# Autoencoder kernel: moving x, y and w in parts of 4096 columns instead of 2048

## The chip, the cores and the metric

One Trainium2 chip, one core of it. The metric is the device time of one execution in microseconds (us); the number compared is the median over runs. Lower is better.

## The reference

`x` is 1024 x 10202 (float32), `w` is 10202 x 32, `b` has 32 entries, and the output has the shape of `x`:

```python
h = jax.nn.sigmoid(x @ w + b)
y_pred = jax.nn.sigmoid(h @ w.T)
```

The kernel must read all 41.8 MB of `x` and write all 41.8 MB of `y`; `w` adds 1.3 MB.

## The kernel before

The 1024 rows are eight tiles of 128 rows, and the columns are five chunks of 2048 (`CHUNK`); the last chunk has 2010 real columns and is padded with zeros. A chunk holds 16 blocks of 128 columns (`CHUNK_BLOCKS`), and a block is not 128 neighbours: block m is every 16th column of the chunk, beginning with m. Four blocks are one round (`ROUND`), so a chunk has 4 rounds and a tile has 20.

SyncE loads (`load`, L113 to L117): one DMA for each tile and chunk, 128 rows of 8192 bytes. `x_sb` has 2 x 5 slots, so two tiles fit. The first ten loads are issued at once behind the load of `w` (L124 to L128); after that, `tile_step` of SyncE (L119) issues the load of chunk c of tile t + 2 once the four rounds of chunk c of tile t are turned.

TensorE does three things for each chunk. `turn` (L269) transposes the chunk's 16 blocks into PSUM, four at a time (L282), where it reads every 16th column of `x_sb`; it waits for the chunk's load (L272). `add` (L286) multiplies the turned blocks with `w` into four quarter sums (L290), and `add_quarters` (L296) adds the quarters. `decode` (L301) multiplies `h` with `w_cols`, the turned `w`, into four PSUM banks (L309). Its order is written out in `chunk_step` (L313): decoding is a tile behind turning, and the last two chunks of a tile are decoded two tiles behind.

VectorE copies each turned round to SBUF (L230), copies the quarters, and turns `w` once at the start (`w_columns`, L238 to L241).

ScalarE applies the sigmoid to the four banks in two halves (`probs`, L168, L176) into `y_sb`, which has 2 x 5 slots like `x_sb`, and issues one DMA for each tile and chunk (`store`, L161 to L166). The store of a chunk is issued between the two halves of the chunk behind it. Before it writes a slot, `probs` waits until the store of two tiles before out of that slot has landed (L171). After the last chunk it issues the last store itself (L220). SyncE waits for all stores at the end (L132, L133).

The rows of a DMA that is issued on SyncE or ScalarE are spread over the 16 DMA engines of the core, and each engine closes its share with a packet of 4 bytes that counts up the semaphore.

Of the kernel before, what the change touches and what calls it, by code (L numbers as in the profile page):

```python
# [3 lines left out]


def rec_autoencoder(nc: bass.Bass, x: bass.AP, w: bass.AP, b: bass.AP, y: bass.AP):

# [7 lines left out]
    ACT = mybir.ActivationFunctionType  # L17

    ROWS, V = x.shape
    D = w.shape[1]  # L20
# [18 lines left out]
    x_tiles = x.rearrange("(t p) v -> t p v", p=P)  # L39
    y_tiles = y.rearrange("(t p) v -> t p v", p=P)  # L40

    def chunk_cols(c):
        return slice(c * CHUNK, min(V, (c + 1) * CHUNK))

    ctx = ExitStack()
    with ctx:
# [6 lines left out]
        def sem(name):  # L53
# [36 lines left out]
        probs_ready = sem("probs_ready")  # L90
        stored = [sem(f"stored{i}") for i in range(2 * CHUNKS)]

        last = (CHUNKS - 1) * CHUNK
        rows_each = CHUNK_BLOCKS
        whole = (V - last) // rows_each
        spread = whole // 16 * 16
        left = V - last - whole * rows_each
        w_loads = [(w_sb[:, 0:CHUNKS - 1, :, :].rearrange("p c m d -> p c (m d)"),
                    w[0:last, :].rearrange("(c p m) d -> p c (m d)", p=P, m=rows_each))]
        w_end_loads = [  # L100
            (w_sb[0:spread, CHUNKS - 1, :, :].rearrange("p m d -> p (m d)"),
             w[last:last + spread * rows_each, :].rearrange("(p m) d -> p (m d)", m=rows_each)),
# [8 lines left out]
        @block.sync  # L111
        def _(sp):
            def load(t, parity, c):  # L113
                cols = chunk_cols(c)
                slot = parity * CHUNKS + c
                sp.dma_start(x_sb[:, slot, 0:cols.stop - cols.start],
                             x_tiles[t, :, cols]).then_inc(x_loaded[slot], 16)  # L117

            def tile_step(t, parity):  # L119
                for c in range(CHUNKS):  # L120
                    sp.wait_ge(round_turned, ROUNDS * t + (c + 1) * CHUNK_ROUNDS)
                    load(t + 2, parity, c)

            for to, rows in w_loads:  # L124
                sp.dma_start(to, rows).then_inc(w_loaded, 16)  # L125
            for t in range(2):
                for c in range(CHUNKS):
                    load(t, t, c)  # L128
            with sp.Fori(0, (TILES - 2) // 2) as i:
                for e in range(2):  # L130
                    tile_step(2 * i + e, e)
            for slot in range(2 * CHUNKS):  # L132
                sp.wait_ge(stored[slot], 16 * TILES // 2)  # L133

        @block.gpsimd
        def _(pool):
# [22 lines left out]
        @block.scalar  # L159
        def _(act):  # L160
            def store(t, parity, c):  # L161
                cols = chunk_cols(c)
                slot = parity * CHUNKS + c
                act.wait_ge(probs_ready, EVACS * (CHUNKS * t + c + 1))
                act.dma_start(y_tiles[t, :, cols],  # L165
                              y_sb[:, slot, 0:cols.stop - cols.start]).then_inc(stored[slot], 16)  # L166

            def probs(t, parity, c, uses, logits=logit_ps):  # L168
                slot = parity * CHUNKS + c
                if uses is not None:  # L170
                    act.wait_ge(stored[slot], 16 * uses)  # L171
                act.wait_ge(logits_ready, CHUNKS * t + c + 1)
                half = CHUNK // EVACS
                for e in range(EVACS):
                    at = slice(e * half, (e + 1) * half)
                    nc.scalar.activation(y_sb[:, slot, at], logits[:, at], ACT.Sigmoid).then_inc(probs_ready, 1)  # L176
                    if e == 0 and (uses is not None or c or parity):

                        if c:
                            store(t, parity, c - 1)  # L180
                        else:
                            store(t - 1, 1 - parity, CHUNKS - 1)

            def hidden(t, parity):
                act.wait_ge(sum_ready, t + 1)  # L185
                nc.scalar.activation(h_sb[:, parity, :], sum_ps[:, P:2 * P], ACT.Sigmoid,  # L186
                                     bias=bias[:, 0:1]).then_inc(h_ready, 1)

            def tile_step(t, parity, late_uses, uses):
                for c in range(CHUNKS):  # L190
                    if c == 1:
                        hidden(t - 1, 1 - parity)
                    if c < LATE:
                        probs(t - 2, parity, CHUNKS - LATE + c, late_uses)
                    else:
                        probs(t - 1, 1 - parity, c - LATE, uses)

            act.wait_ge(w_padded, 1)
            for to, rows in w_end_loads:
                act.dma_start(to, rows).then_inc(w_end_loaded, 16)  # L200
            for g in range(G):
                act.dma_start(bias[g * D:(g + 1) * D, 0:1], b.rearrange("(d o) -> d o", o=1)).then_inc(bias_loaded, 16)
            act.wait_ge(consts_ready, 1)
            nc.scalar.activation(warm[0:1, 0:1], ident[0:1, 0:1], ACT.Sigmoid)  # L204
            act.wait_ge(bias_loaded, 16 * G)
            hidden(0, 0)
            for c in range(CHUNKS - LATE):
                probs(0, 0, c, None)
            tile_step(2, 0, None, None)
            tile_step(3, 1, None, 1)  # L210
            with act.Fori(0, (TILES - 4) // 2) as i:  # L211
                tile_step(2 * i + 4, 0, i + 1, i + 1)
                tile_step(2 * i + 5, 1, i + 1, i + 2)
            last = (TILES - 1) % 2
            hidden(TILES - 1, last)
            probs(TILES - 2, 1 - last, CHUNKS - 2, TILES // 2 - 1)
            probs(TILES - 2, 1 - last, CHUNKS - 1, TILES // 2 - 1, work_ps)
            for c in range(CHUNKS):
                probs(TILES - 1, last, c, TILES // 2 - 1, work_ps if c % 2 else logit_ps)
            store(TILES - 1, last, CHUNKS - 1)  # L220

        @block.vector
        def _(dve):
            def copy_round(t, parity, r, reuse):
                slot = (parity * ROUNDS + r) % TURNED
                bank = turn_ps[r % TURN_BANKS]
                dve.wait_ge(round_turned, ROUNDS * t + r + 1)
                if reuse:
                    dve.wait_ge(round_summed, ROUNDS * t + r + 1 - TURNED)  # L229
                nc.vector.tensor_copy(turned[:, slot, :], bank[:, :]).then_inc(round_copied, 1)  # L230

            def copy_quarters(t, first):
                dve.wait_ge(round_summed, ROUNDS * (t + 1))
                if not first:
                    dve.wait_ge(sum_ready, t)
                nc.vector.tensor_copy(quarters[:, :], sum_ps[:, 0:P]).then_inc(quarters_copied, 1)  # L236

            def w_columns(first, stop):  # L238

                nc.vector.transpose(w_cols[:, first:stop, :].rearrange("k c (i m) -> k c m i", m=CHUNK_BLOCKS),  # L240
                                    w_sb[:, first:stop, :, :]).then_inc(w_cols_ready, stop - first)  # L241

            def tile_step(t, parity, reuse_from, first):
                for r in range(ROUNDS):
                    copy_round(t, parity, r, r >= reuse_from)
                    if r == CHUNK_ROUNDS - 1:
                        copy_quarters(t - 1, first)

            for r in range(ROUNDS):
                copy_round(0, 0, r, r >= TURNED)  # L250
                if r == 3 * CHUNK_ROUNDS - 1:
                    dve.wait_ge(w_loaded, 16 * len(w_loads))
                    w_columns(0, 2)
            for r in range(ROUNDS):
                copy_round(1, 1, r, True)
                if r == CHUNK_ROUNDS - 1:
                    copy_quarters(0, True)
                    w_columns(2, 4)
                if r == 3 * CHUNK_ROUNDS - 1:
                    dve.wait_ge(w_end_loaded, 16 * len(w_end_loads))  # L260
                    w_columns(4, 5)
            with dve.Fori(0, (TILES - 2) // 2) as i:
                for e in range(2):
                    tile_step(2 * i + 2 + e, e, 0, False)
            copy_quarters(TILES - 1, False)

        @block.tensor
        def _(pe):
            def turn(t, parity, use, c, started):  # L269

                slot = parity * CHUNKS + c
                pe.wait_ge(x_loaded[slot], 16 * use)  # L272
                for r in range(c * CHUNK_ROUNDS, (c + 1) * CHUNK_ROUNDS):
                    bank = turn_ps[r % TURN_BANKS]

# [2 lines left out]
                    elif started and r < 2:  # L278
                        pe.wait_ge(round_copied, ROUNDS * t + r - 1)
                    for j in range(ROUND):  # L280
                        m = r % CHUNK_ROUNDS * ROUND + j
                        ins = nc.tensor.transpose(bank[:, j * P:(j + 1) * P], x_sb[:, slot, m::CHUNK_BLOCKS],  # L282
                                                  ident[:, :])
                    ins.then_inc(round_turned, 1)

            def add(t, parity, c):  # L286
# [96 lines left out]
```

## Time and profile before

| | |
|---|---|
| time, median of 3 runs | 213.27 us (213.27 to 213.4) |
| the profiled execution, its own time | 213.52 us |
| its span, first to last instruction | 211.7 us |
| TensorE matmul busy | 174.4 us (82%) |
| VectorE busy | 106.1 us (50%) |
| ScalarE busy | 81.3 us (38%) |
| DMA | 85.06 MB, 402 GB/s over the span |
| issues | 41 on SyncE (one of them w), 40 stores and 7 small ones on ScalarE |

The profiled execution's time is 1.8 us more than its span, which lies around it, and 0.25 us more than the median. A DMA share of 1.00 means that all 16 DMA engines move packets all the time.

### The profile page before, as it was taken

The page shows a single profiled execution, that of the slowest core. Times are in us where ns is not written, and L with a number is a line of the kernel's source. Part 1 is how long each engine was busy: PE and PEld are TensorE (multiplying, and loading weights), DVE is VectorE, ACT ScalarE, POOL GpSimd, SP SyncE. Part 2 cuts the span into 40 slices and gives each one's busy share as a digit, 9 for nine tenths or more (in the row PEclk, how much of TensorE's full clock was granted, in tenths as well). Part 3 has the DMA queues.
Part 4 walks back from the last instruction along what each step waited for, and adds up shares of the span by engine and source line. Part 5 has one row for each costly group of instructions (what it writes and reads, how often), then busy time and mean ns, then how long its engine had stood idle before and what let it go on. Part 6 is the DMA issues. An engine that isn't in the chain of part 4 may idle for free.

```text
span 211.7 us, 5595 instructions
## 1 busy us (share of the span) xinstructions
PE 174.4 (82%) x2256; PEld 126.7 (60%) x2256; DVE 106.1 (50%) x171; ACT 81.3 (38%) x90; POOL 2.9 (1%) x14
## 2 busy tenths in 40 slices
PE   0099896999999999999999999999999998762000
PEld 0098785776777667776777677767776775210000
DVE  0078887865466645665566546664567454000000
ACT  1100000333734363535353535443554355698000
POOL 5000000000000000000000000000000000000000
PEclk9999999999999999999999999999999999999555
DMA  6999999999999999999999999999999999999960
GB/s 194 365 406 425 419 424 421 420 415 426 426 422 422 426 426 421 423 421 424 430 423 423 431 424 423 428 428 422 427 431 423 422 422 416 417 413 419 419 280 23
DMA packets 12408, 85.06 MB, mean 402 GB/s; under 512 B 1518, under 2 KB 1519, under 8 KB 4204
## 3 DMA queue, kind: packets, MB, share of 16 engines
q1 hardware_dynamic: 6288, 42.84, 49.0%
q10 hardware_dynamic: 6108, 42.05, 47.7%
q8 instruction: 9, 0.15, 0.3%
q14 instruction: 3, 0.02, 0.0%
HBM read 43.09 MB, written 41.79 MB: 401 GB/s over the span
## 4 chain that ended last, share of the span: by engine, by line
PE 76%; ACT 5%; issue 4%; DMA 4%; DVE 2%; ACTq 0%; SPq 0%; DVEq 0%
PE work_ps L282 40%; PE work_ps L290 18%; PE logit_ps L309 17%; ACT y_sb L176 5%; DMA x_sb<-in_r_x_dram 4%; DVE turned L230 1%; PE work_ps L298 1%; DVE w_cols L240 1%; ACTq L165 0%; SPq L125 0%; ACT h_sb L186 0%; DVEq L229 0%; ACTq L211 0%; DVE quarters L236 0%; ACTq L185 0%
## 5 line engine op out<-in xcount | busy, mean ns | idle before, releaser
L230 DVE COPY turned<-work_ps 128x512 f32<-128x512 f32 x160 | 99.4, 682 | 70.5 <-PE work_ps L282 70.5
L282 PEld LDWEIGHTS work_ps<-ident,x_sb 128*128 128x128 f32 x640 | 79.8, 196 | 38.6 <-issue 32.5
L282 PE MATMUL work_ps<-ident,x_sb 128*128 128x128 f32 x640 | 91.2, 292 | 12.5 <-DMA x_sb<-in_r_x_dram 10.5
L176 ACT ACTIVATE y_sb<-logit_ps 128x1024 f32<-128x1024 f32 x74 | 72.1, 1029 | 75.9 <-PE logit_ps L309 75.9
L309 PE MATMUL logit_ps<-w_cols,h_sb 32*128 32x512 f32 x296 | 42.2, 639 | 3.1 <-ACT y_sb L176 3.1
L290 PE MATMUL work_ps<-turned,w_sb 128*32 128x128 f32 x1280 | 43.2, 276 | 0.5 <-ACT h_sb L186 0.5
L290 PEld LDWEIGHTS work_ps<-turned,w_sb 128*32 128x32 f32 x1280 | 32.5, 109 | 9.9 <-ACT h_sb L186 5.3
L309 PEld LDWEIGHTS logit_ps<-w_cols,h_sb 32*128 32x128 f32 x296 | 11.6, 182 | 11.9 <-issue 6.8
L186 ACT ACTIVATE h_sb<-work_ps,bias 128x128 f32<-128x128 f32 x8 | 2.9, 368 | 33.1 <-PE work_ps L298 33.1
L176 ACT ACTIVATE y_sb<-work_ps 128x1024 f32<-128x1024 f32 x6 | 6.0, 1089 | 0.0
L309 PE MATMUL work_ps<-w_cols,h_sb 32*128 32x512 f32 x24 | 3.4, 638 | 1.8 <-ACT y_sb L176 1.3
L240 DVE STREAM_TRANSPOSE w_cols<-w_sb 128x1024 f32<-128x1024 f32 (+1 forms) x3 | 4.9, 1624 | 0.0
L236 DVE COPY quarters<-work_ps 128x128 f32<-128x128 f32 x8 | 2.3, 292 | 2.8 <-PE work_ps L290 2.1
L298 PE MATMUL work_ps<-quarters,same_d 128*128 128x128 f32 x16 | 3.2, 281 | 0.0
L309 PEld LDWEIGHTS work_ps<-w_cols,h_sb 32*128 32x128 f32 x24 | 1.0, 182 | 3.7 <-ACT y_sb L176 2.9
L204 ACT ACT_TABLE_LOAD x1 | 1.3, 1283 | 4.6 <-issue 4.6
L298 PEld LDWEIGHTS work_ps<-quarters,same_d 128*128 128x128 f32 x16 | 2.4, 192 | 0.8 <-issue 0.8
L153 POOL TENSOR_SCALAR_AFFINE_SELECT same_d<-same_d 128x128 f32<-128x128 f32 x4 | 1.2, 309 | 0.6
L144 POOL MEMSET w_sb<- 128x512 f32 x1 | 0.5, 526 | 0.3 <-POOLq L372 0.3
L148 POOL TENSOR_SCALAR_AFFINE_SELECT ident<-ident 128x128 f32<-128x128 f32 x1 | 0.3, 293 | 0.2 <-POOL ident L147 0.2
L146 POOL MEMSET x_sb<- 128x38 f32 x2 | 0.3, 131 | 0.1
L204 ACT ACTIVATE warm<-ident 1x1 f32<-1x1 f32 x1 | 0.2, 202 | 0.0
(6 smaller groups left out, 0.8 us busy)
## 6 DMA issues: line engine op xcount, KB each, us to landing
x_sb<-in_r_x_dram SPq DMA_DIRECT2D x32, 1024.0 KB, 23.1
out_dram<-y_sb ACTq DMA_DIRECT2D x32, 1024.0 KB, 16.5
x_sb<-in_r_x_dram SPq DMA_DIRECT2D x8, 1005.0 KB, 26.1
out_dram<-y_sb ACTq DMA_DIRECT2D x8, 1005.0 KB, 16.2
w_sb<-in_L_rec_w_dram SPq DMA_DIRECT2D x1, 1024.0 KB, 5.9
w_sb<-in_L_rec_w_dram ACTq DMA_DIRECT2D x1, 224.0 KB
bias<-in_L_rec_b_dram ACTq DMA_DIRECT2D x4, 0.1 KB, 8.0
w_sb<-in_L_rec_w_dram ACTq DMA_DIRECT2D x1, 26.0 KB
```

Source lines behind the costliest of these rows:

```text
L144: nc.gpsimd.memset(w_sb[:, CHUNKS - 1, :, :], 0.0).then_inc(w_padded, 1)
L153: ins = nc.gpsimd.affine_select(out=v, in_=v, compare_op=ALU.not_equal, fill=1.0, base=-g * D, pattern=[[0, G], [-1, D]], channel_multipli ...
L176: nc.scalar.activation(y_sb[:, slot, at], logits[:, at], ACT.Sigmoid).then_inc(probs_ready, 1)
L186: nc.scalar.activation(h_sb[:, parity, :], sum_ps[:, P:2 * P], ACT.Sigmoid, bias=bias[:, 0:1]).then_inc(h_ready, 1)
L204: nc.scalar.activation(warm[0:1, 0:1], ident[0:1, 0:1], ACT.Sigmoid)
L230: nc.vector.tensor_copy(turned[:, slot, :], bank[:, :]).then_inc(round_copied, 1)
L236: nc.vector.tensor_copy(quarters[:, :], sum_ps[:, 0:P]).then_inc(quarters_copied, 1)
L240: nc.vector.transpose(w_cols[:, first:stop, :].rearrange("k c (i m) -> k c m i", m=CHUNK_BLOCKS), w_sb[:, first:stop, :, :]).then_inc(w_co ...
L282: ins = nc.tensor.transpose(bank[:, j * P:(j + 1) * P], x_sb[:, slot, m::CHUNK_BLOCKS], ident[:, :])
L290: ins = nc.tensor.matmul(sum_ps[j * D:(j + 1) * D, 0:P], w_sb[:, c, r % CHUNK_ROUNDS * ROUND + j, :], turned[:, (parity * ROUNDS + r) % TU ...
L298: nc.tensor.matmul(sum_ps[:, P:2 * P], same_d[:, :], quarters[:, :], start=True, stop=True).then_inc(sum_ready, 1)
L309: ins = nc.tensor.matmul(logits[:, g * BANK:(g + 1) * BANK], h_sb[at, parity, :], w_cols[at, c, :], start=True, stop=True)
```

## The change

Two neighbouring chunks of a tile form one part of 4096 columns, 16384 bytes a row; chunk 4 is a part by itself, 2010 columns as before. Loads and stores move parts: three loads and three stores for each tile in place of five. A block of a part of 4096 columns is every 32nd column of it. The work of the engines still goes chunk by chunk: an even chunk has the blocks 0 to 15 of its part, an odd chunk the blocks 16 to 31.

- The load of a part waits for the turning of both its chunks, and `turn` waits only at an even chunk, for the whole part.
- The store of a part is issued behind its odd chunk (for chunk 4, as before), and `probs` waits for an older store only at an even chunk.
- `w` is laid out to match: 2 x 4096 bytes for each partition in place of 4 x 2048. `w_columns` writes with a step of 32 columns, and a chunk's logits of one bank are 512 neighbouring columns of `y`; so one half of `probs` writes two runs of 512 columns, 1024 apart, in place of 1024 neighbours.

```diff
-    def chunk_cols(c):
-        return slice(c * CHUNK, min(V, (c + 1) * CHUNK))
+    def part_cols(c):
+        return slice((c - c % 2) * CHUNK, min(V, (c - c % 2 + 2) * CHUNK))
+
+    def part_chunks(c):
+        return 1 if c == CHUNKS - 1 else 2
...
+        def part_of(buf, parity, c):
+            first = parity * CHUNKS + c - c % 2
+            return buf[:, first:first + part_chunks(c), :].rearrange("p a b -> p (a b)")
...
-        w_loads = [(w_sb[:, 0:CHUNKS - 1, :, :].rearrange("p c m d -> p c (m d)"),
-                    w[0:last, :].rearrange("(c p m) d -> p c (m d)", p=P, m=rows_each))]
+        w_loads = [(w_sb[:, 0:CHUNKS - 1, :, :].rearrange("p (a c) m d -> p a (c m d)", c=2),
+                    w[0:last, :].rearrange("(a p m) d -> p a (m d)", p=P, m=2 * rows_each))]
...
             def load(t, parity, c):
-                cols = chunk_cols(c)
-                slot = parity * CHUNKS + c
-                sp.dma_start(x_sb[:, slot, 0:cols.stop - cols.start],
-                             x_tiles[t, :, cols]).then_inc(x_loaded[slot], 16)
+                cols = part_cols(c)
+                sp.dma_start(part_of(x_sb, parity, c)[:, 0:cols.stop - cols.start],
+                             x_tiles[t, :, cols]).then_inc(x_loaded[parity * CHUNKS + c], 16)
 
             def tile_step(t, parity):
-                for c in range(CHUNKS):
-                    sp.wait_ge(round_turned, ROUNDS * t + (c + 1) * CHUNK_ROUNDS)
+                for c in range(0, CHUNKS, 2):
+                    sp.wait_ge(round_turned, ROUNDS * t + (c + part_chunks(c)) * CHUNK_ROUNDS)
                     load(t + 2, parity, c)
...
             def store(t, parity, c):
-                cols = chunk_cols(c)
-                slot = parity * CHUNKS + c
-                act.wait_ge(probs_ready, EVACS * (CHUNKS * t + c + 1))
-                act.dma_start(y_tiles[t, :, cols],
-                              y_sb[:, slot, 0:cols.stop - cols.start]).then_inc(stored[slot], 16)
+                if c % 2 or c == CHUNKS - 1:
+                    cols = part_cols(c)
+                    act.wait_ge(probs_ready, EVACS * (CHUNKS * t + c + 1))
+                    act.dma_start(y_tiles[t, :, cols], part_of(y_sb, parity, c)[:, 0:cols.stop - cols.start]
+                                  ).then_inc(stored[parity * CHUNKS + c - c % 2], 16)
 
             def probs(t, parity, c, uses, logits=logit_ps):
-                slot = parity * CHUNKS + c
-                if uses is not None:
-                    act.wait_ge(stored[slot], 16 * uses)
+                if uses is not None and c % 2 == 0:
+                    act.wait_ge(stored[parity * CHUNKS + c], 16 * uses)
                 act.wait_ge(logits_ready, CHUNKS * t + c + 1)
-                half = CHUNK // EVACS
+                cols = part_of(y_sb, parity, c).rearrange("p (g a v) -> p a g v", g=G, v=BANK)[:, c % 2, :, :]
+                per = G // EVACS
                 for e in range(EVACS):
-                    at = slice(e * half, (e + 1) * half)
-                    nc.scalar.activation(y_sb[:, slot, at], logits[:, at], ACT.Sigmoid).then_inc(probs_ready, 1)
+                    nc.scalar.activation(cols[:, e * per:(e + 1) * per, :],
+                                         logits[:, e * per * BANK:(e + 1) * per * BANK].rearrange(
+                                             "p (g v) -> p g v", v=BANK),
+                                         ACT.Sigmoid).then_inc(probs_ready, 1)
...
-                nc.vector.transpose(w_cols[:, first:stop, :].rearrange("k c (i m) -> k c m i", m=CHUNK_BLOCKS),
-                                    w_sb[:, first:stop, :, :]).then_inc(w_cols_ready, stop - first)
+                nc.vector.transpose(w_cols[:, first:stop, :].rearrange("k c v -> k (c v)").rearrange(
+                                        "k (i m) -> k m i", i=D),
+                                    w_sb[:, first:stop, :, :].rearrange("p c m d -> p (c m) d")
+                                    ).then_inc(w_cols_ready, stop - first)
...
-                slot = parity * CHUNKS + c
-                pe.wait_ge(x_loaded[slot], 16 * use)
+                if c % 2 == 0:
+                    pe.wait_ge(x_loaded[parity * CHUNKS + c], 16 * use)
+                blocks = part_of(x_sb, parity, c).rearrange("r (p m) -> r m p", p=P)
...
-                        m = r % CHUNK_ROUNDS * ROUND + j
-                        ins = nc.tensor.transpose(bank[:, j * P:(j + 1) * P], x_sb[:, slot, m::CHUNK_BLOCKS],
-                                                  ident[:, :])
+                        m = (c % 2 * CHUNK_ROUNDS + r % CHUNK_ROUNDS) * ROUND + j
+                        ins = nc.tensor.transpose(bank[:, j * P:(j + 1) * P], blocks[:, m, :], ident[:, :])
```

## Rows read from the trace of the kernel before

**Rows 1.** The page: packets of all DMA queues, and each queue's packets, MB, share.
```profile
DMA packets 12408, 85.06 MB, mean 402 GB/s; under 512 B 1518, under 2 KB 1519, under 8 KB 4204
q1 hardware_dynamic: 6288, 42.84, 49.0%
q10 hardware_dynamic: 6108, 42.05, 47.7%
q8 instruction: 9, 0.15, 0.3%
```

**Rows 2.** Windows: start:end, length, each engine's busy us, granted clock, DMA share, GB/s.
```profile
0.00:5.30 5.30, 0.00 (x0) 0.00 (x0) 0.00 (x0) 0.72 (x1) 2.87 (x14) 1.00 0.60 195
5.30:10.60 5.30, 0.14 (x1) 0.17 (x2) 0.00 (x0) 0.77 (x2) 0.00 (x0) 1.00 1.04 364
10.60:20.00 9.40, 9.40 (x108) 8.82 (x112) 7.25 (x12) 0.00 (x0) 0.00 (x0) 1.00 1.00 412
20.00:40.00 20.00, 17.39 (x266) 14.48 (x254) 17.09 (x25) 0.37 (x1) 0.00 (x0) 1.00 1.01 423
...
160.00:201.00 41.00, 27.42 (x324) 15.89 (x316) 10.30 (x18) 23.25 (x26) 0.00 (x0) 0.93 1.01 419
201.00:204.00 3.00, 0.00 (x0) 0.00 (x0) 0.00 (x0) 0.00 (x0) 0.00 (x0) 0.50 0.95 392
...
206.00:208.00 2.00, 0.00 (x0) 0.00 (x0) 0.00 (x0) 0.00 (x0) 0.00 (x0) 0.50 0.09 37
```

**Rows 3.** DMA queues, 205.5 to 211.7 us: packets, MB, share of 16 engines.
```profile
q10 hardware_dynamic: 27, 0.18, 7.0%
```

**Rows 4.** One line's instructions: L133 of SyncE, then the store issued at 194.9.
```profile
L133 SPq EVENT_SEMAPHORE  x5: 17/28/28, 201.3 to 211.3; - x5
...
DMA to landing us min/median/max: 16.4/16.4/16.4
```

**Rows 5.** DMA queues, 100 to 160 us, loads and stores together.
```profile
DMA packets 3519, 25.58 MB, mean 426 GB/s; under 512 B 386, under 2 KB 386, under 8 KB 929
...
q10 hardware_dynamic: 1762, 12.83, 50.8%
q1 hardware_dynamic: 1756, 12.74, 50.5%
```

**Rows 6.** DMA queues, 10.6 to 14 us: tiny packets only on q10.
```profile
q10 hardware_dynamic: 76, 0.00, 1.3%
```

**Rows 7.** DMA queues, 3 to 4 us: rows of w, 2048 bytes, only.
```profile
q1 hardware_dynamic: 170, 0.35, 103.5%
```

**Rows 8.** DMA queues where only stores run, 172 to 201 us.
```profile
DMA packets 1664, 12.09 MB, mean 417 GB/s; under 512 B 185, under 2 KB 185, under 8 KB 442
...
q10 hardware_dynamic: 1663, 12.07, 101.1%
```

**Rows 9.** One line, L116: the first two loads, issued at 1.3 and 1.8 us.
```profile
DMA to landing us min/median/max: 9.1/10.2/11.4
```

**Rows 10.** One line, L116: the load of tile 7, chunk 3; timeline of its part's turning.
```profile
L116 SPq DMA_DIRECT2D x_sb<-in_r_x_dram x1: 333/333/333, 128.8 to 128.8; - x1
...
DMA to landing us min/median/max: 34.1/34.1/34.1
```
```profile
165.26 0.94 PE L282 MATMUL work_ps<-ident,x_sb 128*128 128x128 f32 x6
```

**Rows 11.** One line, L165: the stores of tile 0, chunk 0, then chunk 1.
```profile
L165 ACTq DMA_DIRECT2D out_dram<-y_sb x1: 373/373/373, 44.7 to 44.7; - x1
```
```profile
L165 ACTq DMA_DIRECT2D out_dram<-y_sb x1: 363/363/363, 48.9 to 48.9; - x1
```

**Rows 12.** One line, L116: the load of tile 4, chunk 1.
```profile
L116 SPq DMA_DIRECT2D x_sb<-in_r_x_dram x1: 333/333/333, 55.5 to 55.5; - x1
```

**Rows 13.** Groups: TensorE on x_sb (step of 16 columns), and on neighbours.
```profile
L282 PE MATMUL work_ps<-ident,x_sb 128*128 128x128 f32 x640 | 91.2, 292 | 12.5 <-DMA x_sb<-in_r_x_dram 10.5 <-DVE turned L230 2.1
...
L298 PE MATMUL work_ps<-quarters,same_d 128*128 128x128 f32 x16 | 3.2, 281 | 0.0
```

More of the change, by code:

```diff
@@ L126, in _ @@
             for t in range(2):
-                for c in range(CHUNKS):
+                for c in range(0, CHUNKS, 2):
                     load(t, t, c)
@@ L131, in _ @@
                     tile_step(2 * i + e, e)
-            for slot in range(2 * CHUNKS):
-                sp.wait_ge(stored[slot], 16 * TILES // 2)
+            for parity in range(2):
+                for c in range(0, CHUNKS, 2):
+                    sp.wait_ge(stored[parity * CHUNKS + c], 16 * TILES // 2)
         @block.gpsimd
```

## The prediction

> **What bounds the kernel now.** I read the page's DMA part first, then windows over the whole span, then the end. The page by itself misleads: TensorE is busy 82% of the span and the chain of waits runs through it. But the queue rows [rows 1] give the two data queues 49.0% and 47.7% of the time of all 16 DMA engines, 96.7% together, and the windows [rows 2] show a DMA share of 1.00 or more from 5.3 us on to 201 us. So the 16 DMA engines work without a gap. TensorE and ScalarE have nothing left to do from 201 us on [rows 2]; what lies behind them is stores that were queued: the last store is issued at 194.9 and lands 16.4 us later, and SyncE's last wait ends at 211.3, 0.4 us ahead of the end of the span [rows 4].
>
> The end has a second feature. In 206 to 208 us the DMA share is 0.09 [rows 2], and 205.5 to 211.7 us holds 27 packets, 7.0% of 16 engines [rows 3]: 0.070 x 6.2 x 16 = 6.9 us of engine time in 6.2 us, so essentially one late engine. That engine, not the mean, ends the kernel, some 5.5 us behind the others. A likely cause is the nine instruction packets: 0.3% of 16 engines' span is 10.2 us, 1.1 us each [rows 1], and five of them on one engine would make that lag (an estimate; the rows don't say which engine).
>
> So the time is: start until packets flow, then the late engine's packets one behind the other. TensorE or ScalarE matters only if it lets the queues run dry.
>
> **The packet's price.** Two queues at once, 100 to 160 us [rows 5]: (50.8% + 50.5%) x 60 x 16 = 972.5 us for 3518 packets, 386 of them tiny. A tiny packet's price comes from a stretch in which q10 carries nothing else [rows 6]: 1.3% x 3.4 x 16 = 0.71 us for 76, or 9.3 ns each. Then the data packets take (972.5 - 3.6) / 3132 = 309.4 ns for 8164 bytes on average. A packet that carries 4 bytes costs 9.3 ns, so I take 9.3 ns as the fixed part of every packet and 300.1 ns as bytes, 27.2 GB/s for each engine. A packet of 16384 bytes is then 9.3 + 602 = 611 ns against 621 for two of 8192.
> Bounds. From above: rows of w of 2048 bytes took 1.035 x 16 / 170 = 97.4 ns [rows 7]; the line through that and 309.4 has a fixed part of 26.4 ns. But this is the start, where the engines are still filling, and I don't take it. From below zero savings: the fixed part stays for every 8 KB, if the hardware cuts a row of 16 KB anyway. A loss per byte can't be excluded either: the only packets of 16 KB in the trace, the instruction packets, took 1.1 us each, but they go to another memory; I take that only as a reason to keep a tail.
> The mixed stretch moves 426 GB/s [rows 5]. The Trainium skill ("DMA: Bandwidth & Descriptors", section "Where 436 GB/s comes from") puts the ceiling at 435 GB/s; by that page no packet size could gain more than about 2% of the stream, and 16384 bytes in 611 ns, 429 GB/s, lies under it.
>
> **The change part by part**, for one engine, which has 8 of the 128 rows of every DMA:
> 1. Data packets of x and y. Before 5 chunks x 8 tiles x 2 directions x 8 rows = 640; after, 3 parts: 384. 256 fewer x 9.3 = 2.38 us.
> 2. Semaphore packets. q1's 6288 packets are 5120 rows of x, 512 of w and 656 = 41 issues x 16 [rows 1], one for each engine and issue. 32 issues fewer x 9.3 ns = 0.30 us.
> 3. w: 32 rows an engine become 16: 0.15 us.
> Sum 2.83 us, all on the path, as that engine has no gap.
> 4. The first load is now two chunks. The first two loads land at 1.3 + 9.1 = 10.4 and 1.8 + 11.4 = 13.2 [rows 9], so TensorE starts at about 13.2 less 0.2 of the savings, some 2.6 us later, and all behind it shifts. Cover: the last store is issued at 194.9 + 2.6 = 197.5 and the late engine is busy until 211.3 - 2.8 = 208.5. Cost 0; without that cover it would be 2.6 us.
> 5. Later stores. The first store goes out with chunk 1: at 48.9 + 2.6 = 51.5 in place of 44.7 [rows 11], 6.8 us later. The loads use the engines alone for that time, so all loads finish about 6.8 us earlier and stores run alone longer. Loads alone move 423 GB/s [rows 2] against 426, 0.7% of 6.8 = 0.05 us lost. Stores alone take (1.011 x 464 - 1.7) / 1478 = 317 ns a packet [rows 8] against 309.4: 22 packets an engine more x 7.6 ns = 0.17 us. Together 0.2 us.
> 6. Later loads, and waits for a whole part. Chunk 2 of tile 7 now waits for chunk 3's bytes: issued 128.8, landed 34.1 later at 162.9, against turning at 165.3 [rows 10], 2.4 us of slack, which becomes over 10 with the shift of 2.6 and the loads' 6.8. Cost 0. Behind a late load stand `turn`, then `add`, `decode` and ScalarE.
> 7. The y slots: a part is free when its odd chunk's store has landed. Stores are up to 6.8 us later in the middle, against queueing that the two-tile buffer covers: no wait of ScalarE on a store is seen now. Cost 0, or the same few us as in 4 if it appears.
> 8. TensorE reads x with a step of 32 columns. Now a transpose with a step of 16 takes 292 ns, one on neighbours 281 [rows 13], 4% apart. I take 0 more; the bound is another 4% of 2.2 us a chunk, 0.1 us, hidden behind the stream. VectorE's turning of w and ScalarE's two runs of 512 are bounded the same way: neither is on the DMA path, and a gain there would be hidden as well.
> Net 2.83 - 0.2 = 2.6 us. The profiled execution goes from 213.52 to 210.9, and the median of 213.27 to 210.7.
>
> **The rivals.**
> A. The row of 16 KB gains less. If it is cut in two, only steps 2 and 3 remain, 0.45 less 0.2: 213.0. Or part of the tiny packet's 9.3 ns is the semaphore write itself, and a data packet's fixed part lies between 0 and 9.3; at a third of the way, 3.1 ns, it is 272 x 3.1 = 0.84, + 0.3 - 0.2 = 0.9 us and 212.3. Nothing in the rows excludes that, as no data packet of another size runs in a steady stretch. The Trainium skill ("DMA: Bandwidth & Descriptors", section "Why small descriptors are slow") tells of a fixed cost of about 3 cycles for each packet, which at the 850 MHz of the page's ceiling is an estimate of 3.5 ns and would give 212.2. The two together 0.17.
> B. A fixed part of 26.4 ns [rows 7]: 272 x 26.4 = 7.2, + 0.3 - 0.2: 206.0. Values between B and the forecast are included. 0.08.
> C. Slower: both queues run dry just behind the first store. By then 20 loads are issued (four tiles, 20.9 MB), w (1.3) and one store of 2.1: 24.3 MB. The windows move 1.0 + 1.9 + 3.9 + 8.5 = 15.3 MB by 40 us [rows 2], and the other 9.0 at 423 GB/s take until 61.3, or 60.6 with the savings. The next load needs chunk 1 of tile 4's buffer free: 55.5 + 2.6 = 58.1 [rows 12], and its bytes come about 1.1 us later. The margin is 1.4 us (the late engine has its lag on top). From there on, each us by which TensorE is later at that point is a us of idle DMA. If the 128-byte step slows a turned chunk by 0.4 us (a fifth), 22 chunks make 8.8 us, 5 to 7 of them dry: 2.83 - 6 gives 216.5. Against it: the 4% of step 8, and TensorE has 3 us a tile in hand, as a tile takes it 5 x 4.3 = 21.5 us and the DMA 10.45 MB / 426 = 24.5. 0.10.
> D. The lag of the late engine changes, for it depends on where instruction packets fall: each is 1.1 us up or down. One more takes the time to 211.8; it widens the range, and with three or more of them it is slower, 0.03.
>
> **How the numbers follow.** Forecast, with one instruction packet either way, 0.62: 209.6 to 211.8. A 0.17, B 0.08, C and D 0.13. A measurement of this kernel can tell about 0.2% (0.4 us) from no change. Faster: 0.62 + 0.08 + most of A (0.11) = 0.81; same 0.07, of A's cut row and small dry gaps; slower 0.12. The range from 208.6 to 213.3 takes in the forecast and A, and leaves out half of B and nearly all of C.
>
> **What would show it.** Packets down from 12408 to about 7540 and a mean time of data packets in the mixed stretch near 611 ns a 16 KB packet, GB/s at 429 to 430 in place of 426: steps 1 to 3. If the packet count stays, A. TensorE's first transpose near 13.0; first store near 51.5; no TensorE wait on a load behind it; the share at 1.00 through 55 to 65 us (else C); the lone engine's stretch at the end again 5 to 6 us (else D); transposes at 292 ns (step 8).

## The result and the profile after

The changed kernel takes 211.94 us (median of 13, 211.56 to 213.5) against 213.34 for the kernel before (13 runs): the ratio is 0.9947, with a 95% interval of 0.9927 to 0.9967. So it is faster, by 1.1 us by the ratio and 1.4 by the medians, where 2.6 were forecast. One execution of e2_stores (219.08 us) and one of e6_tail (214.74 us) were in a slower state, over 1.5% above the fastest of the same kernel, and stand in no median or ratio below.

The page of the changed kernel, whose profiled execution is the longest of the 13, 213.5 us (columns as in [rows 1]):

```profile
span 211.7 us, 5493 instructions
...
PEclk9999999699999999999999999999999999999755
DMA  5999999999999999999999999999999998689992
GB/s 221 391 384 411 427 433 430 409 434 433 394 391 393 433 423 429 430 429 424 424 433 429 439 416 431 434 427 426 424 435 424 429 433 340 261 348 435 432 410 122
DMA packets 7544, 85.06 MB, mean 402 GB/s; under 512 B 1006, under 2 KB 1007, under 8 KB 3436
## 3 DMA queue, kind: packets, MB, share of 16 engines
q1 hardware_dynamic: 3728, 42.84, 48.7%
q10 hardware_dynamic: 3804, 42.05, 47.1%
q8 instruction: 9, 0.15, 0.3%
```

The packets fell from 12408 [rows 1] to 7544, as the change says. But the GB/s line has two hollows that the kernel before lacks: 391 to 394 in the slices from 53 to 69 us, and 340, 261, 348 in those from 175 to 190. Windows of the changed kernel show both (columns as in [rows 2]):

```profile
54.00:66.00 12.00, 12.00 (x164) 8.53 (x164) 6.81 (x12) 5.11 (x7) 0.00 (x0) 1.00 1.02 395
100.00:160.00 60.00, 60.00 (x791) 43.42 (x790) 35.37 (x58) 28.11 (x32) 0.00 (x0) 1.00 1.01 429
...
178.00:180.00 2.00, 2.00 (x39) 1.81 (x41) 2.00 (x4) 1.15 (x2) 0.00 (x0) 1.00 0.57 230
180.00:182.00 2.00, 2.00 (x48) 1.04 (x44) 0.31 (x1) 0.57 (x1) 0.00 (x0) 1.00 0.10 41
...
206.00:208.00 2.00, 0.00 (x0) 0.00 (x0) 0.00 (x0) 0.00 (x0) 0.00 (x0) 0.50 0.84 351
208.00:210.00 2.00, 0.00 (x0) 0.00 (x0) 0.00 (x0) 0.00 (x0) 0.00 (x0) 0.50 0.11 44
```

In the steady stretch, 100 to 160 us, the DMA moves 429 GB/s against 426 [rows 5]: the longer packets do their part. In 54 to 66 us the share is 1.02 and yet only 395 GB/s move; the packets themselves take longer there. From 58 to 60 us the loads' queue moved only 0.06 MB; the next load is issued at 59.0, and the packet records have 30 of 84 load packets of 16384 bytes that take over 0.7 us in 54 to 66 us, up to 1.9, where the median of such a packet is 0.61. In 180 to 182 us most engines stand idle: a share of 0.10 is 1.6 engines of 16.

TensorE, too, had a stretch that no row before the change shows: 37.5 to 41 us at a granted clock of 0.51, so practically all of it at 1.2 GHz, the lower level. Just ahead of it TensorE had had short idle times while it waited for VectorE and for `h`.

```profile
37.50:41.00 3.50, 3.50 (x39) 3.12 (x32) 1.03 (x2) 0.00 (x0) 0.00 (x0) 0.51 1.02 435
```

All other work behind it came later. Was that chance, and did it cost? A second set of executions of the same kernel, with another profile, tells.

### The profile page after: what moved, and what is told of

It reads as the page before. It is cut to its first block, busy times and chain, and to the rows that moved or that the text cites. A ratio compares the mean times of both kernels' runs of the same rounds, so it can differ in the third digit from the quotient of the medians.

```text
span 211.7 us, 5493 instructions
## 1 busy us (share of the span) xinstructions
PE 175.9 (83%) x2256; PEld 128.0 (60%) x2256; DVE 106.5 (50%) x171; ACT 81.4 (38%) x90; POOL 2.9 (1%) x14
## 2 busy tenths in 40 slices
DMA packets 7544, 85.06 MB, mean 402 GB/s; under 512 B 1006, under 2 KB 1007, under 8 KB 3436
## 4 chain that ended last, share of the span: by engine, by line
PE 77%; ACT 6%; DMA 5%; issue 4%; DVE 2%; ACTq 0%; SPq 0%; DVEq 0%
PE work_ps L299 40%; PE work_ps L306 18%; PE logit_ps L325 17%; ACT y_sb L187 5%; DMA x_sb<-in_r_x_dram 5%; DVE turned L244 1%; PE work_ps L314 1%; DVE w_cols L254 1%; ACT h_sb L200 0%; SPq L134 0%; ACTq L176 0%; DVEq L243 0%; ACTq L225 0%; DVE quarters L250 0%; ACTq L199 0%
## 5 line engine op out<-in xcount | busy, mean ns | idle before, releaser
L299 PEld LDWEIGHTS work_ps<-ident,x_sb 128*128 128x128 f32 x640 | 80.8, 196 | 40.7 <-issue 34.5
L299 PE MATMUL work_ps<-ident,x_sb 128*128 128x128 f32 x640 | 92.3, 295 | 14.3 <-DMA x_sb<-in_r_x_dram 12.2
L306 PE MATMUL work_ps<-turned,w_sb 128*32 128x128 f32 x1280 | 43.7, 278 | 0.5 <-ACT h_sb L200 0.5
```

What stands on the lines that cost most here:

```text
L299: ins = nc.tensor.transpose(bank[:, j * P:(j + 1) * P], blocks[:, m, :], ident[:, :])
L306: ins = nc.tensor.matmul(sum_ps[j * D:(j + 1) * D, 0:P], w_sb[:, c, r % CHUNK_ROUNDS * ROUND + j, :], turned[:, (parity * ROUNDS + r) % TU ...
```

## Experiments

Times are medians; the ratio is to the kernel before on the same chip (its medians were 213.0 to 213.4). The runs were made on several chips, so their ratios compare better than their times.

| run | what is changed | us | ratio, 95% interval |
|---|---|---|---|
| e11_after_again | the changed kernel | 211.79 | 0.9951 (0.9928 to 0.9974) |
| e3_both | change without its layout | 211.75 | 0.9941 (0.9921 to 0.9962) |
| e1_loads | loads in parts only | 212.87 | 0.9995 (0.9976 to 1.0014) |
| e2_stores | stores in parts only | 217.22 | 1.0193 (1.0148 to 1.0238) |
| e9_4k | rows of 4096 bytes | 218.99 | 1.0277 (1.0261 to 1.0293) |
| e4_before_late | before, TensorE late | 213.35 | 1.0016 (1.0007 to 1.0025) |
| e5_after_late | changed, TensorE late | 214.37 | 1.0054 (1.0036 to 1.0072) |
| e12_late_stores_early | late, tile 0 stored by chunk | 213.89 | 1.0039 (1.0024 to 1.0054) |
| e13_late_front | late, front fed by chunks | 213.27 | 1.0005 (0.9987 to 1.0024) |
| e14_late_tail | late, last tiles stored by chunk | 214.93 | 1.0079 (1.0058 to 1.01) |
| e15_late_both | late, both | 212.61 | 0.9972 (0.9961 to 0.9982) |
| e6_tail | last two tiles stored by chunk | 212.09 | 0.9986 (0.9958 to 1.0013) |
| e8_ends | both ends by chunk | 211.78 | 0.9941 (0.993 to 0.9953) |
| e7_start | first tile by chunk | 211.48 | 0.992 (0.9901 to 0.9939) |
| e10_first | only the first load split | 211.17 | 0.9911 (0.9889 to 0.9932) |

Except for e4, e5, e9 and e11, they have the layout of the kernel before (blocks at every 16th column, `w` in rows of 2048 bytes), where two neighbouring slots hold a part's 16384 bytes as well, and ScalarE's and SyncE's loops are written out.

### The changed kernel again

> The changed kernel once more, on the chip of the two others, for a profile to compare with the one in which TensorE had a stretch of half clock. Supply theory: with no such stretch its last store is issued about 1.4 us earlier, near 196.9, and the span is 209.8 to 210.2; with one, 211.4 to 211.8.

```profile
36.00:44.00 8.00, 7.51 (x110) 5.97 (x113) 5.72 (x10) 2.31 (x3) 0.00 (x0) 1.00 1.01 427
...
54.00:66.00 12.00, 12.00 (x162) 8.92 (x158) 6.98 (x12) 6.19 (x7) 0.00 (x0) 1.00 1.01 427
174.00:178.00 4.00, 4.00 (x59) 3.03 (x56) 2.26 (x5) 1.94 (x2) 0.00 (x0) 1.00 0.90 375
178.00:182.00 4.00, 2.95 (x60) 1.44 (x48) 0.55 (x2) 1.94 (x2) 0.00 (x0) 1.00 0.61 253
```

This profile, of 211.6 us, has no stretch at the lower level, and the first hollow is gone: 427 GB/s in 54 to 66 us. The second is still there. The last store is issued 2.0 us earlier (196.2 against 198.2), and the span is 209.8 against 211.7. So between these two executions a short stretch at the lower level goes with 1.9 us. The single executions agree by their mean granted clock, which is a link and no proof, as only these two have a profile: in both sets together, ten of 25 had a mean granted clock of 0.960 to 0.962 and took 212.35 to 214.06 us; the other fifteen, at 0.967 to 0.974, took 211.45 to 211.97. The kernel before shows hardly any such step: of its 89 executions beside these runs, the 26 at 0.956 or less have a median of 213.4 us, and the 11 at 0.965 or more one of 213.1. The changed kernel's two groups have medians of 212.8 and 211.6. So an execution of the higher group saves 1.5 us, and one of the lower group about 0.5.

### The change without its layout, and its two halves

```diff
-                sp.dma_start(x_sb[:, slot, 0:cols.stop - cols.start],
+                rows = x_sb[:, slot:slot + n, :].rearrange("p a b -> p (a b)")
+                sp.dma_start(rows[:, 0:cols.stop - cols.start],
                              x_tiles[t, :, cols]).then_inc(x_loaded[slot], 16)
```

(and the same for `y_sb`; n is 2 where a pair moves as one.)

> The kernel before, with loads and stores in parts, but with the blocks at every 16th column, one run of 1024 for each half of the sigmoid, and w as before: the change without its layout. Supply theory: as the changed kernel, 211.9 +- 0.3, with some executions a good us slower than others. Rival, the step of 32 columns or the two runs cost the gain: 210.7.

211.75: as the changed kernel. Steps of 32 columns, two runs a half and `w` in longer rows are worth nothing that can be seen.

> The kernel before, with only the loads of x in parts (rows of 16384 bytes into two neighbouring slots); stores, blocks, steps and w stay. Supply theory (every packet saved counts, and the rest of the gain was lost because stores came too late for the queues): 128 data and 16 semaphore packets fewer for each DMA engine at 9.3 ns are 1.3 us, stores are not held back by a second chunk, so 212.0 us and no stretch of the DMA share under 0.9 between 50 and 195 us. Rival, late start of TensorE (about 2 us, as the first load is twice as long) reaches the end: 213.3 - 1.3 + 1.9 = 213.9.

> The kernel before, with only the stores of y in parts. Supply theory: 1.3 us of packets saved, but a part's first chunk waits 4.2 us for its second, so the DMA queues run low near 60 us and near 180 us: the share falls under 0.9 in some 2 us window between 175 and 190, and the time lies between 212.2 and 212.8, less than the loads alone gain. Rival, the late start alone is the loss: 212.0, with no dip of the share.

Neither came out. Loads alone gain nothing, and stores alone lose 4.1 us, so the two halves don't add up to the whole. The queues of 100 to 150 us show what is different, first with the loads in parts, then with the stores in parts (q1 loads, q10 stores; packets, MB, share):

```profile
q1 hardware_dynamic: 999, 11.40, 53.7%
q10 hardware_dynamic: 1366, 9.93, 47.2%
```
```profile
q10 hardware_dynamic: 989, 12.23, 57.5%
q1 hardware_dynamic: 1260, 9.15, 43.5%
```

With equal rows the two queues share evenly (50.8% and 50.5% [rows 5]). With unequal rows the queue of the longer rows takes more: 12.23 MB against 9.15 where the stores have them. The loads are then behind, and TensorE, which never waits for x in the kernel before but for the first load, waits for it three times more, 17.0 us in all of which the first wait is 10.1; a load takes up to 47.8 us to land, where the longest of the kernel before took 35.0. The queues then stand nearly empty ahead of the last stores: this accounts for the loss of the stores alone. Why the loads alone gain nothing is not shown as well; the loads are then the ones ahead, the whole moves 425 GB/s from 100 to 160 us, no more than the 426 of the kernel before [rows 5], and 356 GB/s from 178 to 187. The row of the waits and a window of the kernel with stores in parts:

```profile
PE work_ps L313 <- DMA x_sb<-in_r_x_dram: 17.0, 4, 10.1
```
```profile
178.00:187.00 9.00, 5.68 (x92) 3.89 (x88) 2.77 (x5) 3.18 (x4) 0.00 (x0) 1.00 0.22 91
```

### The price of a packet

```diff
+                half = CHUNK // 2
-                sp.dma_start(x_sb[:, slot, 0:cols.stop - cols.start],
-                             x_tiles[t, :, cols]).then_inc(x_loaded[slot], 16)
+                sp.dma_start(x_sb[:, slot, 0:half],
+                             x_tiles[t, :, cols.start:cols.start + half]).then_inc(x_loaded[slot], 16)
+                sp.dma_start(x_sb[:, slot, half:cols.stop - cols.start],
+                             x_tiles[t, :, cols.start + half:cols.stop]).then_inc(x_loaded[slot], 16)
```

> The kernel before with every load and store of x and y in two DMAs of 4096 bytes a row. Price of a packet by itself: 640 data packets and 80 semaphore packets more for each DMA engine at 9.3 ns are 6.7 us: 220.0 us. If a data packet's fixed part were 3.1 ns: 216.0. If 26.4 ns: 231.

```profile
DMA packets 6916, 25.11 MB, mean 418 GB/s; under 512 B 767, under 2 KB 767, under 8 KB 6916
```

218.99, or 5.9 us more than the kernel before. Over the 720 packets more of each DMA engine this is 8.2 ns each on average, a little under the 9.3 of a tiny packet, and far from 3.1 and from 26.4. The window of 100 to 160 us moves 418 GB/s with rows of 4096 bytes, 426 with 8192, 429 with 16384.

But the price is not the same in every stretch. Windows of 20 to 40 us, where only loads run, and of 191 to 202 us, where only stores run: rows of 4096 bytes, then the kernel before (its 20 to 40 us move 423 GB/s [rows 2]), then the changed kernel again (e11_after_again):

```profile
20.00:40.00 20.00, 17.40 (x270) 15.02 (x273) 17.10 (x26) 0.37 (x1) 0.00 (x0) 1.00 1.03 410
191.00:202.00 11.00, 7.00 (x40) 1.65 (x32) 0.00 (x0) 8.55 (x10) 0.00 (x0) 0.80 1.03 400
```
```profile
191.00:202.00 11.00, 1.14 (x8) 0.31 (x8) 0.00 (x0) 3.85 (x5) 0.00 (x0) 0.69 1.01 417
```
```profile
20.00:40.00 20.00, 17.37 (x262) 14.91 (x265) 17.11 (x26) 0.37 (x1) 0.00 (x0) 1.00 1.01 427
191.00:202.00 11.00, 2.00 (x16) 0.34 (x12) 0.00 (x0) 5.16 (x6) 0.00 (x0) 0.76 1.01 425
```

A whole row of x or y, 40808 bytes, occupies an engine for 16 x 40808 / (GB/s) ns, and with its share of the closing packets it is 11.25 packets at 4096 bytes, 5.625 at 8192 and 3.375 at 16384. From the rates, a packet costs 6 to 9 ns where only loads run (410, 423, 427 GB/s), 5 ns where both run (418, 426, 429) and 12 to 13 ns where only stores run (400, 417, 425). An engine moves some 29, 72 and 27 rows of the changed kernel in the three kinds of stretch, so the packets saved, 2.25 a row, are worth about 2.2 us, w included. This is an estimate from rounded rates. Why a packet is cheapest where both queues run stays open.

### TensorE late, before and after the change

```diff
+                if not started and c == 0:
+                    for _ in range(16):
+                        nc.tensor.transpose(turn_ps[0][:, 0:P], ident[:, :], ident[:, :])
```

> The kernel before, with 16 transposes of ident ahead of TensorE's first block (no result used), which puts TensorE and all behind it some 2 us later. Supply theory: the kernel before has stores queued all the way to its end, so the time stays within 0.3 us of 213.3. Rival, TensorE's start always reaches the end: 215.3.

> The changed kernel with the same 16 transposes ahead of TensorE's first block. Supply theory: its DMA queues run dry, so it is TensorE's and ScalarE's pace that sets its end, and about the whole delay of 2 us arrives: 213.5 to 214. Rival, the end is the DMA engines' total and the loss lies elsewhere: 211.9.

The same 16 transposes cost the kernel before 0.3 us (0.1 to 0.5), although its last store is issued at 198.05 in place of 194.9 [rows 4] (the profile also has a stretch at the lower clock); they cost the changed kernel 2.4 us by the medians, 214.37 against 211.94. How late they make it can be read where the front matters: the load that is issued at 56.97 us in the profile without a slow stretch (e11_after_again) is issued at 60.14 here, 3.2 us later. Its timeline and its window near 60 us:

```profile
199.33 0.34 ACTq L176 DMA_DIRECT2D out_dram<-y_sb  x1
```
```profile
54.00:66.00 12.00, 12.00 (x167) 8.76 (x165) 7.75 (x13) 5.66 (x7) 0.00 (x0) 1.00 0.97 355
```

So the change took away most of the cover that had made TensorE's pace free. Between 54 and 66 us this kernel moves 355 GB/s; 72 GB/s less than the 427 without delay over 12 us are 0.86 MB, 2.0 us of the DMA.

### Which hollow costs

The delay is a magnifier: with it, each cure can be tried by itself.

> Loads and stores in parts in the layout of before, with the 16 transposes ahead of TensorE's first block that put 2.4 us on the changed kernel, but the stores of the first tile in chunks, so that they start one chunk, 4.2 us, earlier. If the DMA engines lose their time near 60 us, where loads and the first stores run low (rival C of the prediction), that cure is enough: 212.0 to 212.6, though the dry stretch near 180 us is still there. If the stretch near 180 us is what costs: 214.4, as with the delay and stores in parts.

213.89 is neither. Its window of 50 to 54 us moved only 362 GB/s; the likely reading is that, with the first stores earlier, the loads still in parts ran low ahead of them. So the front was fed better:

```diff
-        return c < CHUNKS - 1 and (True)
+        return c < CHUNKS - 1 and t not in (2, 3)
```

> Parts in the layout of before, TensorE late by the same 16 transposes; the front is fed by chunks: stores of tile 0, and loads of tiles 2 and 3, each its own DMA (TensorE still waits for both of a part). If the place near 55 us is what costs: 212.2. If it is the one near 180 us: 214.2.

> Parts in the layout of before, TensorE late by the same 16 transposes, and only the stores of the last two tiles in chunks. If the place near 180 us is what costs: 212.3. If it is the one near 55 us: 214.4, as with all stores in parts, and no dry stretch is seen near 180 us.

> Both cures together, TensorE still late. If both places cost: 212.0 or less, with each cure alone between that and 214.4. If one alone costs: the same as the cure of that one, 0.2 us more for the extra packets.

Windows of 50 to 66 and 178 to 188 us, of the cure at the front, the cure at the end, and both:

```profile
50.00:66.00 16.00, 16.00 (x220) 11.98 (x222) 10.23 (x17) 7.73 (x9) 0.00 (x0) 1.00 1.02 426
178.00:188.00 10.00, 8.34 (x114) 4.84 (x106) 2.77 (x5) 5.19 (x7) 0.00 (x0) 1.00 0.54 225
```
```profile
50.00:66.00 16.00, 16.00 (x217) 12.11 (x216) 9.83 (x17) 8.13 (x9) 0.00 (x0) 1.00 0.99 379
178.00:188.00 10.00, 8.34 (x122) 5.05 (x116) 3.07 (x6) 4.58 (x6) 0.00 (x0) 1.00 0.86 350
```
```profile
50.00:66.00 16.00, 16.00 (x218) 12.01 (x217) 10.12 (x17) 8.06 (x9) 0.00 (x0) 1.00 1.01 417
178.00:188.00 10.00, 8.34 (x110) 5.08 (x114) 2.78 (x6) 4.87 (x6) 0.00 (x0) 1.00 0.65 265
```

Cured at the front alone, the late kernel goes from 214.37 to 213.27 (1.0054 to 1.0005 by the ratios; 214.37 is the changed kernel's own layout, and parts in the layout of before were not run late without a cure). The cure at the end alone makes it 214.93, no better at all, though its end is fuller (350 GB/s). With both it is 212.61. So the front costs first. The end costs only once the front is cured, 0.7 us more. TensorE's pace by itself does not set the end: the profile with the front cured issues its last store at 199.9, later than the 199.33 without a cure, and yet its span is 210.9 against 212.8 us. Each of the three missed its number: the first by 1.1 us, so the two places are not independent, and with both cures 0.8 us of the 2.4 remain against the kernel with both ends by chunk and no delay (211.78, below).

### Ends by chunk, without the delay

> Loads and stores in parts in the layout of before, but the stores of the last two tiles in chunks. 4 packets of 9.3 ns and the like more for each part: 0.3 us of the gain given back. Supply theory, if the dry stretch near 180 us is what counts: 211.0; if it is the stretch near 60 us: still 211.9, with the share at 1.0 from 170 to 200 us all the same.

> As the one with chunk stores in the last two tiles, and the first tile too moves its chunks 0 and 1 in two loads and stores all chunks by themselves: TensorE starts at 10.5 as before, the first store goes out at about 44.7. Supply theory: no dry stretch is left, all packets saved but 0.5 us worth of them: 210.9, or 2.3 us under before, and the executions agree within 0.4 us. Rival, the gain is lost in something else than supply: 211.9.

> The kernel with both ends in chunks, but the last two tiles stored in parts again: TensorE starts at 10.5, the first tile's stores go out by chunk, the dry stretch before the end is back but earlier by TensorE's 2 us. If that stretch costs the last packets nothing once TensorE is early: 211.6, as both ends in chunks gave less 0.2. If it costs by itself, whenever it comes: over 212.

> Loads and stores in parts in the layout of before, but the first two chunks of the first tile are two loads. TensorE and all behind it come 2 us earlier than in the change, at the price of one packet for each row. Supply theory: the median falls from 211.9 to 211.5 or less, and an execution with a stretch of half clock on TensorE is no longer over a us slower. Rival, TensorE's start does not matter for the change: 211.9 with the same spread.

```diff
-        return c < CHUNKS - 1 and (True)
+        return c < CHUNKS - 1 and (t > 0 or c > 0)
```

(the edit of e10_first: only tile 0's chunks 0 and 1 are two loads.) Chunk stores at the end bring nothing, again: 212.09 against 211.75 (0.9986 against 0.9941 by the ratios), with a wide spread, 211.44 to 214.12. With both ends by chunk the executions do agree (211.57 to 211.96), which was expected, but at 211.78, not 210.9. Then the first tile alone gave 211.48, and the first load alone, the smallest cure, 211.17 (six executions; four of them at a granted clock of 0.965 or more took 211.0 to 211.2, two at 0.959 and 0.960 took 211.9), better than expected. Page and windows of that kernel, then its last store:

```profile
span 209.4 us, 5385 instructions
...
DMA packets 7944, 85.06 MB, mean 406 GB/s; under 512 B 1022, under 2 KB 1023, under 8 KB 3708
```
```profile
50.00:66.00 16.00, 16.00 (x222) 11.98 (x221) 10.18 (x17) 7.98 (x9) 0.00 (x0) 1.00 1.01 426
178.00:188.00 10.00, 6.99 (x74) 2.58 (x74) 0.29 (x1) 7.22 (x9) 0.00 (x0) 1.00 0.82 340
```
```profile
L186 ACTq DMA_DIRECT2D out_dram<-y_sb x1: 338/338/338, 195.9 to 195.9; - x1
...
DMA to landing us min/median/max: 13.0/13.0/13.0
```

It has (12408 - 7944) / 16 = 279 packets fewer for each engine than the kernel before; at 8.2 ns that is 2.3 us, less the 0.2 of step 5 2.1, and it measured 2.05 by the medians, 1.9 by the ratio. By the prices of the single stretches it is about 2.0. In this version the packets' price is nearly all paid out. The second hollow is still in it and costs little: the likely reading is that most engines go idle while the late one still has packets, and that it is the late one that ends the kernel (as in [rows 3]), so that splitting the last stores adds packets to it and feeds only the others. The packet records fit this: in the changed kernel's two profiles and in this one at least one engine is at work at every moment of the hollow, and the stretch at the end with fewer than 15 engines at work lasts 3.0 to 3.2 us, where it is 7.2 in the kernel before. The others have lost time in the hollow that the late one has not. No view names the engine, so this is argued, not shown. This version is faster than both kernels: 0.9911 of the kernel before, and 0.6 us under the changed one on the same chip.

## Why the prediction was right or wrong

**Steps 1 to 3, the packets: right in kind, too dear by some 0.6 us.** A row of 16384 bytes goes as one packet (7544 in all, forecast about 7540), takes 611 ns in the packet records (median), as worked out, and the steady stretch moves 429 GB/s (forecast 429 to 430). The price is 8.2 ns on average in the run with short rows, and by stretch 5 ns where both queues run, 6 to 9 where only loads and 12 to 13 where only stores do. The 304 packets an engine that are saved are then about 2.2 us (2.5 at 8.2 ns), not 2.83. The term was read from packets of 4 bytes in a stretch with loads alone, and applied to the whole run, most of which has both queues. Rival A's cut row is out, as the count fell, and so is B: 26.4 ns is found nowhere. A's other half, a fixed part between 0 and 9.3 ns, was in part right: where both queues run it is 5. The Trainium skill ("DMA: Bandwidth & Descriptors", section "Why small descriptors are slow (HBM only)") tells of about 3 cycles a packet, an estimate of 3.5 ns at the 850 MHz of the same page's ceiling. That would make the run with rows of 4096 bytes 2.5 us slower for 720 packets; it was 5.9 slower.

**Step 4, the later start, is the step that failed.** The prediction gave it a cost of 0, with the late engine's backlog at the end as cover. The start itself was less late than worked out: the first load of 2 MB lands after 10.8 us, and TensorE starts at 12.23, 1.8 us later and not 2.6. Yet it cost: splitting that one load brings 0.6 us (211.79 to 211.17), 0.5 among the executions at the higher clock. Then the numbers close: 2.6, less 0.6 for the price and 0.5 for the start, is 1.5, which is what the changed kernel saves at the higher clock (211.6 against 213.1); with the load split it is 2.0 (211.1). Where in the kernel these 0.5 us are lost is not shown: at the higher clock the front is full with and without the split (427 and 429 GB/s from 54 to 66 us), and 178 to 188 us moves 326 against 340 GB/s, worth 0.3 us of the mean engine. Beyond that, the cover was looked at in one place only, the end. The place that fails first when TensorE comes still later is the front, where the stores have not begun or have just begun, and the loads are issued at TensorE's pace in lumps of two chunks.

**Rival C was the mechanism of the slower executions and of the late kernels, and it had the wrong trigger.** Its place (near 60 us) was right. So was its price, a us of the DMA engines for each us of delay: the load near 58 us was issued at 57.0, 59.0 and 60.1 in three profiles, and 54 to 66 us lost 0, 0.9 and 2.0 us against 427 GB/s. But by these figures the loss begins near 58.1 (an estimate), the very time that the prediction gave that load, where it counted on 1.4 us more; in the undisturbed kernel the margin is there because the load is issued at 57.0. C was given 0.10, because it was tied to transposes slowed by a fifth, which did not come: the change without its layout takes the same time. What came instead was a stretch of 3.5 us at 1.2 GHz on TensorE, seen in one profile, with ten of 25 executions slower at a lower mean clock. The kernel before hides such a stretch (the profile of e4 has one, at an unchanged time); the changed one shows it. This widens the spread and moves the median up by 0.2 to 0.3 us. What sets off the stretch stays open.

**Steps 5 and 6: right, with a consequence that was missed.** The loads end earlier (the last lands at 162.8 in place of 168.1) and TensorE waits for no load behind the first. But then the stores have all 16 engines to themselves while TensorE feeds them at its own pace, and ScalarE issues them in lumps: the queues of most engines run dry from 178 us on. The prediction has no term for that. (Its 317 ns for a store packet in step 5 is 316 by its own numbers, which changes nothing.) In the changed kernel curing it by chunk stores gained nothing that was measured; in the late ones, with the front cured, it cost 0.7 (213.27 to 212.61).

**Step 7: right.** No wait of ScalarE on a store is in the waits of the changed kernel. **Step 8: right**, by the change without its layout. **Rival D:** the page again has nine instruction packets, and nothing had to be explained by their number. But the prediction's sign for D, a lone stretch of 5 to 6 us at the end, did not hold: the share is 0.84 in 206 to 208 us and 0.11 in 208 to 210, a tail of some 3 us, because the other engines lost time in the hollow. That the instruction packets are what makes one engine late was not tried and stays open.

## What to carry to other kernels

Where DMA engines bound a kernel, longer rows pay by the packet; read the price from each kind of stretch (loads alone, both, stores alone), as here it went from 5 to 13 ns. Joining transfers also makes them come later and in lumps, so the cover has to be checked at the point where the queues hold least, which was here the start of the second stream and not the end, and against the largest delay that an execution can bring. In this kernel it paid to keep the very first load small, and to join loads and stores together or not at all.

## What was not expected

The share of the DMA engines that a queue gets depends on its row length: with loads at 8192 and stores at 16384 bytes a row the stores moved 12.23 MB and the loads 9.15 in the same 50 us; with loads at 16384 it was 11.40 to 9.93 for the loads. Joined on one side only, half of the saving of packets gave no gain, or a loss of 4.1 us.

A queue that began again after it ran low did not show as idle: the DMA share stayed at 1.02 while 395 GB/s moved in place of 427, as single load packets took up to 1.9 us in place of 0.61. The GB/s of a window shows it, the share doesn't.
